# Three single-bank score buffers in place of two, for both kinds of scores, with exponentials of 512 columns

### What does this kernel compute?

```python
xn = layernorm(x)
c_kv = xn @ W_dkv.T
q = (xn @ W_dq.T @ W_uq.T)                       # 16 heads
q_lat = einsum("bhtd,hdl->bhtl", q, k_eff)       # k_eff from W_dq, W_uq, W_uk
attn = softmax(causal(q_lat @ c_kv.T / sqrt(16)))
y = (attn @ c_kv) @ v_eff                        # v_eff from W_uv, W_o, per head
x = x + y
h = layernorm(x) @ weight @ aux_weight1 @ aux_weight2
out = x + tanh(h + bias)
```

### Which lines change?

The eight PSUM banks are divided anew: `st_ps` has three banks instead of four, `s_ps` three instead of two. Each transposed bank is signalled, exponentiated and freed by itself, so there are ten exponentials of 512 columns in a step where there were five of 1024. A bank v of the transposed scores waits for exponential v-3, a unit of the plain scores for the maxima of the unit three before. In VectorE's queue `remainder` of steps 0 and 1 stands after unit 5 instead of 6, and `add_bias` after unit 7 instead of 8. The tile `nm` is widened from 48 to 128 columns (the rest zero), and its transpose with it. The one-time products of the start use other banks of the two tensors.

```diff
+BANKS = 2 * PAIRS
+DEEP = 3
...
-        scrap = sb("scrap", [P, 2, T], BF16)
-        nm = sb("nm", [P, 2, 3, NM], BF16)
+        scrap = sb("scrap", [P, DEEP, T], BF16)
+        nm = sb("nm", [P, 2, P], BF16)
...
-        st_ps = pb("st_ps", [P, 2, 2, T])
-        s_ps = pb("s_ps", [P, 2, T])
+        st_ps = pb("st_ps", [P, DEEP, T])
+        s_ps = pb("s_ps", [P, DEEP, T])
...
-                    wait_apart(sp, st_full, (4 * k - 2 + s) * PAIRS, sp_passed)
+                    wait_apart(sp, st_full, (4 * k - 2 + s) * BANKS, sp_passed)
...
-                nc.gpsimd.tensor_scalar(nm[:, i, 0], m, -1.0, 1.0, ALU.mult, ALU.mult).then_inc(neg, 1)
+                nc.gpsimd.tensor_scalar(nm[:, i, 0:NM], m, -1.0, 1.0, ALU.mult, ALU.mult).then_inc(neg, 1)
...
-                act.wait_ge(st_full, n * PAIRS + (u + 1))
-                wait(act, pv_ok, n - 1 + (u + 2) // PAIRS)
-                nc.scalar.activation(probs[p_slot(par, s, 0, u)][:], st_ps[:, (s + u) % 2, :, :], ACT.Exp,
-                                     scale=SCALE).then_inc(exp_ok, 1)
+                for b in range(2):
+                    v = n * BANKS + 2 * u + b
+                    act.wait_ge(st_full, v + 1)
+                    wait(act, pv_ok, n - 1 + (u + 2) // PAIRS)
+                    nc.scalar.activation(probs[p_slot(par, s, 0, u)][:, b, :], st_ps[:, v % DEEP, :], ACT.Exp,
+                                         scale=SCALE).then_inc(exp_ok, 1)
...
-                        scrap[:, i % 2, at:at + w], s_ps[:, i % 2, at:at + w], causal[:, T - w:T], 1.0, MASKED,
+                        scrap[:, (n * UNITS + i) % DEEP, at:at + w], s_ps[:, (n * UNITS + i) % DEEP, at:at + w], causal[:, T - w:T], 1.0, MASKED,
...
-                    if a and s < 2 and i == 6:
+                    if a and s < 2 and i == 5:
...
-                    if d and s > 1 and i == 8:
+                    if d and s > 1 and i == 7:
...
-                    last = nc.tensor.transpose(sh_bf[0:3 * NM, 0:P],
-                                               nm[:, (s + 1) % 2].rearrange("p i m -> p (i m)"), ident_b[:])
+                    last = nc.tensor.transpose(sh_bf[:, 0:P], nm[:, (s + 1) % 2], ident_b[:])
...
-                wait(pe, exp_ok, n * PAIRS + (u - 1))
                 for b in range(2):
-                    to = st_ps[:, (s + u) % 2, b, :]
+                    v = n * BANKS + 2 * u + b
+                    wait(pe, exp_ok, v - (DEEP - 1))
+                    to = st_ps[:, v % DEEP, :]
...
-                last.then_inc(st_full, 1)
+                    last.then_inc(st_full, 1)
...
-                wait(pe, s_read, n * UNITS + (i - 1))
+                wait(pe, s_read, n * UNITS + (i - (DEEP - 1)))
                 for hh, j, at in unit_parts(i):
                     h = HQ * q + hh
-                    last = mm(s_ps[:, i % 2, at:at + P * (j + 1)], qs[to][0:ROWS, h, P * j:P * (j + 1)],
+                    last = mm(s_ps[:, (n * UNITS + i) % DEEP, at:at + P * (j + 1)], qs[to][0:ROWS, h, P * j:P * (j + 1)],
                               ks[to][0:ROWS, h, 0:P * (j + 1)], start=True, stop=True)
...
-                pe.wait_ge(exp_ok, n * PAIRS)
+                pe.wait_ge(exp_ok, n * BANKS)
```

More of the change, by code:

```diff
@@ L266, in heads_bank @@
             if known(b) and b == 0:
-                return (st_ps[:, 0, 0, :], st_ps[:, 0, 1, :], st_ps[:, 1, 0, :], s_ps[:, 1, :])[p]
+                return (st_ps[:, 0, :], st_ps[:, 1, :], st_ps[:, 2, :], s_ps[:, 1, :])[p]
             return pv_ps[:]
@@ L353, in prelude @@
             def prelude():
-                for t in (wk, wv, wq, ident, ident_b, causal, after):
+                for t in (wk, wv, wq, ident, ident_b, causal, after, nm):
                     nc.gpsimd.memset(t[:], 0.0)
@@ L407, in negate @@
                 wait_apart(pool, s_read, n * UNITS + UNITS, passed)
-                nc.gpsimd.tensor_scalar(nm[:, i, 0], m, -1.0, 1.0, ALU.mult, ALU.mult).then_inc(neg, 1)
+                nc.gpsimd.tensor_scalar(nm[:, i, 0:NM], m, -1.0, 1.0, ALU.mult, ALU.mult).then_inc(neg, 1)
                 pool.wait_ge(neg, n * 5 + 1)
-                nc.gpsimd.tensor_tensor(nr[:, i, 0], m, nm[:, i, 0], ALU.add).then_inc(neg, 1)
+                nc.gpsimd.tensor_tensor(nr[:, i, 0], m, nm[:, i, 0:NM], ALU.add).then_inc(neg, 1)
                 wait_apart(pool, neg, n * 5 + 2, passed)
-                nc.gpsimd.tensor_scalar(nm[:, i, 1], nr[:, i, 0], -1.0, 1.0, ALU.mult, ALU.mult)\
+                nc.gpsimd.tensor_scalar(nm[:, i, NM * 1:NM * 2], nr[:, i, 0], -1.0, 1.0, ALU.mult, ALU.mult)\
                     .then_inc(neg, 1)
                 pool.wait_ge(neg, n * 5 + 3)
-                nc.gpsimd.tensor_tensor(nr[:, i, 1], nr[:, i, 0], nm[:, i, 1], ALU.add).then_inc(neg, 1)
+                nc.gpsimd.tensor_tensor(nr[:, i, 1], nr[:, i, 0], nm[:, i, NM * 1:NM * 2], ALU.add).then_inc(neg, 1)
                 wait_apart(pool, neg, n * 5 + 4, passed)
-                nc.gpsimd.tensor_scalar(nm[:, i, 2], nr[:, i, 1], -1.0, 1.0, ALU.mult, ALU.mult)\
+                nc.gpsimd.tensor_scalar(nm[:, i, NM * 2:NM * 3], nr[:, i, 1], -1.0, 1.0, ALU.mult, ALU.mult)\
                     .then_inc(neg, 1)
@@ L626, in prelude @@
                 dve.wait_ge(consts, 1)
-                prep(0, gqk[:], st_ps[0:L, 0, 0, 0:L])
-                prep(1, wk[L:P, :], st_ps[L:P, 0, 1, 0:C])
-                prep(2, wv[L:P, :], st_ps[L:P, 1, 0, 0:C])
+                prep(0, gqk[:], st_ps[0:L, 0, 0:L])
+                prep(1, wk[L:P, :], st_ps[L:P, 1, 0:C])
+                prep(2, wv[L:P, :], st_ps[L:P, 2, 0:C])
                 for p in range(4):
@@ L634, in prelude @@
                 low0(3)
-                prep(3, m1T[:], st_ps[:, 1, 1, :].rearrange("p (t c) -> p t c", t=CT))
+                prep(3, m1T[:], s_ps[:, 2, :].rearrange("p (t c) -> p t c", t=CT))
                 prep(4, wf[:], s_ps[:, 0, :].rearrange("p (t c) -> p t c", t=CT))
@@ L683, in prelude @@
                 for c in range(CT):
-                    last = mm(st_ps[0:L, 0, 0, 0:L], wuq[:, c, :], wuk[:, c, :], start=c == 0, stop=c == CT - 1)
+                    last = mm(st_ps[0:L, 0, 0:L], wuq[:, c, :], wuk[:, c, :], start=c == 0, stop=c == CT - 1)
                 last.then_inc(prep_mm, 1)
                 pe.wait_ge(prep_out, 1)
-                mm(st_ps[L:P, 0, 1, 0:C], gqk[:], wdq[:], start=True, stop=True).then_inc(prep_mm, 1)
+                mm(st_ps[L:P, 1, 0:C], gqk[:], wdq[:], start=True, stop=True).then_inc(prep_mm, 1)
                 for c in range(CT):
-                    last = mm(st_ps[L:P, 1, 0, 0:C], wuv[:, c, :], woT[:, c, :], start=c == 0, stop=c == CT - 1)
+                    last = mm(st_ps[L:P, 2, 0:C], wuv[:, c, :], woT[:, c, :], start=c == 0, stop=c == CT - 1)
                 last.then_inc(prep_mm, 1)
@@ L700, in prelude @@
                     for c in range(CT):
-                        last = mm(st_ps[:, 1, 1, C * m:C * (m + 1)], wa1[:, c, P * m:P * (m + 1)], w1T[:, c, :],
+                        last = mm(s_ps[:, 2, C * m:C * (m + 1)], wa1[:, c, P * m:P * (m + 1)], w1T[:, c, :],
                                   start=c == 0, stop=c == CT - 1)
```

### What does the profiler show before the change?

The page is one execution under the profiler, slowest core; times in us unless marked ns, Lnnn a source line. Parts: engine busy times, 40 slices in busy tenths (PEclk is TensorE's granted clock), DMA queues, the critical chain, the costliest instruction groups (busy, mean ns, idle before and its releaser), DMA issues.

```text
span 1614.3 us, 34758 instructions
## 1 busy us (share of the span) xinstructions
PE 1533.7 (95%) x11802; PEld 902.6 (56%) x11802; DVE 1185.1 (73%) x5070; ACT 1034.2 (64%) x1441; POOL 691.5 (43%) x1484
## 2 busy tenths in 40 slices
PE   6999999999999999999999999999999999999995
PEld 3455555555555555555555555555555555565553
DVE  5777777777777777777777777777777777777771
ACT  2666666666666666666666666666666666666653
POOL 2344444444444444444443444443435443445332
PEclk8999999999999999999999999999999999999997
DMA  6234333333333333333333333243334243333220
GB/s 163 83 91 112 92 101 101 99 94 106 92 103 99 98 101 100 97 95 108 91 109 93 97 97 113 84 116 93 93 100 111 81 119 91 96 101 92 75 68 27
DMA packets 171316, 156.70 MB, mean 97 GB/s; under 512 B 21830, under 2 KB 171142, under 8 KB 171142
## 3 DMA queue, kind: packets, MB, share of 16 engines
q1 hardware_dynamic: 171142, 154.50, 33.9%
HBM read 35.32 MB, written 16.78 MB: 32 GB/s over the span
## 4 chain that ended last, share of the span: by engine, by line
PE 76%; DVE 16%; issue 4%; ACT 3%; POOL 1%; DMA 0%; SPq 0%; POOLq 0%; DVEq 0%
PE pv_ps L817 18%; PE s_ps L800 16%; PE st_ps L787 13%; DVE scrap L593 9%; PE pv_ps L767 7%; PE st_ps L782 5%; PE sh_ps L738 4%; PE pv_ps L719 3%; PE sh_ps L742 3%; DVE qrest L580 2%; PE sh_ps L734 2%; PE sh_ps L750 2%; DVE yb L606 2%; PE sh_ps L745 1%; DVE hb L616 1%
## 5 line engine op out<-in xcount | busy, mean ns | idle before, releaser
L593 DVE CUSTOM_DVE_ANT_0 scrap<-s_ps,causal 128x512 bf16<-128x512 f32 (+3 forms) x2048 | 905.0, 485 | 370.2 <-PE s_ps L800 366.2
L498 ACT ACTIVATE probs<-st_ps 128x1024 f32<-128x1024 f32 x640 | 653.6, 1021 | 222.3 <-PE st_ps L787 219.4
L800 PE MATMUL s_ps<-ks,qs 96*128 96x512 bf16 (+3 forms) x2048 | 479.9, 303 | 49.5 <-DVE mx L593 39.1
L787 PE MATMUL st_ps<-qs,ks 99*128 99x512 bf16 (+3 forms) x2048 | 442.7, 299 | 0.0
L782 PE MATMUL st_ps<-after,ident_b 128*128 128x256 bf16 (+1 forms) x1280 | 322.0, 252 | 0.6 <-ACT probs L498 0.6
L800 PEld LDWEIGHTS s_ps<-ks,qs 96*128 96x128 bf16 x2048 | 175.0, 97 | 235.0 <-DVE mx L593 144.2
L817 PE MATMUL pv_ps<-probs,vv 128*32 128x512 f32 (+3 forms) x4096 | 302.2, 435 | 1.7 <-ACT probs L498 1.1
L787 PEld LDWEIGHTS st_ps<-qs,ks 99*128 99x128 bf16 x2048 | 200.9, 98 | 119.6 <-issue 31.1
L426 POOL TENSOR_TENSOR x<-x,yb 128x256 f32<-128x256 f32 x128 | 92.8, 725 | 396.2 <-DVE yb L606 396.2
L817 PEld LDWEIGHTS pv_ps<-probs,vv 128*32 128x32 f32 x4096 | 125.8, 109 | 199.7 <-issue 176.5
L503 ACT ACTIVATE yT<-pv_ps 128x512 f32<-128x512 f32 x128 | 76.4, 597 | 196.1 <-PE pv_ps L817 196.1
(11 more groups left out here) (102 smaller groups left out, 1555.2 us busy)
## 6 DMA issues: line engine op xcount, KB each, us to landing
qs<-qpart SPq DMA_DIRECT2D x384, 128.0 KB, 2.4
ks<-kpart SPq DMA_DIRECT2D x384, 128.0 KB, 2.4
xin<-x SPq DMA_DIRECT2D x32, 512.0 KB, 3.6
x<-x SPq DMA_DIRECT2D x32, 512.0 KB, 4.1
out<-xo SPq DMA_DIRECT2D x64, 256.0 KB, 2.3
qs<-nmT SPq DMA_DIRECT2D x128, 12.0 KB
wa<-w_a SPq DMA_DIRECT2D x2, 256.0 KB, 3.5
woT<-w_oT SPq DMA_DIRECT2D x1, 256.0 KB, 3.3
```

What stands on the lines that cost most here:

```text
L498: nc.scalar.activation(probs[p_slot(par, s, 0, u)][:], st_ps[:, (s + u) % 2, :, :], ACT.Exp, scale=SCALE).then_inc(exp_ok, 1)
L593: last = nc.vector.tensor_tensor_reduce(scrap[:, i % 2, at:at + w], s_ps[:, i % 2, at:at + w], causal[:, T - w:T], 1.0, MASKED, ALU.add, A ...
L787: last = mm(to[:, at:at + T - P * j], ks[par][0:K_ST, h, P * j:P * (j + 1)], qs[par][0:K_ST, h, P * j:], start=False, stop=True, skip_grou ...
L800: last = mm(s_ps[:, i % 2, at:at + P * (j + 1)], qs[to][0:ROWS, h, P * j:P * (j + 1)], ks[to][0:ROWS, h, 0:P * (j + 1)], start=True, stop= ...
```

### How long did it take before?

| | before |
|---|---|
| time, median of 3 (lowest, highest) | 1617.5 us (1616.1, 1617.6) |
| profiled execution, its span | 1616.15 us, 1614.3 us |
| TensorE (PE) busy | 1533.7 us, 95% |
| VectorE (DVE) busy | 1185.1 us, 73% |
| ScalarE (ACT) busy | 1034.2 us, 64% |
| GpSimd (POOL) busy | 691.5 us, 43% |
| granted TensorE clock, mean | 0.991 of full speed |

### What happened to the run time?

Faster: a run takes 6.3% less time than it did.

| | before | after |
|---|---|---|
| time, median of 4 (lowest to highest) | 1617.55 us (1616.1 to 1617.61) | 1515.36 us (1513.48 to 1516.09) |
| ratio to before | 1 | 0.9368, 95% interval 0.9352 to 0.9385 |
| TensorE busy | 1533.7 us, 95% | 1479.1 us, 98% |
| VectorE busy | 1185.1 us, 73% | 1175.8 us, 78% |
| ScalarE busy | 1034.2 us, 64% | 1041.6 us, 69% |

The granted clock is 0.989 after and 0.991 before, so the clock has no part in it.

The account below looks back on a forecast made before the run. The prediction took TensorE to set the end, held up by VectorE. From 1617 us it took 60 for the third `s_ps` bank and added 15 for waits on three `st_ps` banks: 1572 us, range 1540 to 1606.

Parts of the forecast that it names:

- The third bank gives 60 us: Plain scores' ring `s_ps`: TensorE writes unit i while unit i-2 is still read; 60 of the 144 us wait come back.
- "I count nothing" for the two earlier VectorE pieces: VectorE's queue: the earlier `remainder` and `add_bias` free `pv_ps` sooner; counted as nothing.
- "I count nothing" for the wider maxima transpose: TensorE's transpose of the maxima, widened: one matmul in a step, counted as nothing.
- Split exponentials cost ScalarE 110 us busy: ScalarE's exponentials in two halves: 640 x 0.17 = +110 us busy, 64% to about 72%, mostly off the path.
- Three `st_ps` banks cost 15 us: Transposed scores' ring: where ScalarE first does copies or a tanh, TensorE waits for a pair's second bank, about 15 us.
- The way to the other side: ScalarE's queue delays the second bank 0.25 us in half of 640 pairs: +80 against -60, 1637 us; chance of slower 0.11.

### Why was the prediction wrong?

The kernel went from 1617.5 to 1515.4 us, a gain of 102 us; 45 us had been forecast (1572 us, 1540 to 1606).

**Main cause of the outcome.** TensorE set the end and was held up by VectorE: its weight loads for the plain scores waited 144.2 us for maxima before and 23.1 us after, and VectorE's share of the chain that ended last fell from 16% to 2%. Not one cause but three make the gain. The largest part comes from the third bank of plain scores: with that ring put back to two banks and all else kept, the kernel took 1573.4 us, 58 us more. The other two parts are VectorE's order, 35 us (1550.6 us with both pieces put back), and the wide maxima tile, 25 us (1540.0 us with the narrow tile put back). The prediction had the first part and set the other two to nothing, and these two are what it missed.

**The third bank gives 60 us: the mechanism right, the size close by luck.** It measured 58 us, and the wait for maxima is what it took away: with two banks put back the weight loads waited 129.1 us for them and the matmuls 29.1 us, with three 23.1 us and nothing that shows. That VectorE, at about 75% load, can keep up was right as well. But the 60 was picked between the matmuls' 39 and the weight loads' 144 us without a working, and neither wait reads as time: 106 us less of the one and 29 us less of the other were worth 58 us.

**"I count nothing" for the two earlier VectorE pieces: the first failed step.** The prediction said that `pv_ps` comes free sooner and gave no reason why that should be worth nothing. Alone in the kernel before, the moves gave 27 us (1591.0 us). By the length of the steps in the trace both pieces have a part, an estimated 16 us for `add_bias` and 12 for `remainder`. Behind unit 6 there stood 0.69 + 0.25 + 0.42 = 1.36 us of VectorE work between two units of maxima, and TensorE stopped 0.91 us there. With the piece moved it stops 0.23 and 0.75 us, so these stops are not what `remainder`'s move took away. The step is 0.19 us shorter all the same, and what is gone is the wait of the next projection, whose weights go in when `remainder` has emptied `pv_ps`: 13.7 us in 61 stops before, none after. Beside the third bank the moves give 35 us, and by two paths. The larger is `add_bias`: with `add_bias` alone put back the kernel took 1537.7 us, 22 us more. ScalarE stood 59.5 us in all for the biased sums before its tanh, instead of 6.1. The exponentials queued behind that tanh came late, and TensorE's weight loads of the mask products stood 40.6 us for them instead of 10.0, the matmuls 21.3 us instead of 0.6. The other 13 us are `remainder`'s, and the projection's wait for `pv_ps` measures them: 13.8 us with both pieces put back, none with `add_bias` alone put back.

**"I count nothing" for the wider maxima transpose: the second failed step.** With 48 columns put back the kernel took 1540.0 us. From the matmul ahead of the narrow one to the one behind it took 0.48 us, against 0.28 us with 128 columns, in about three quarters of the steps, and 0.61 against 0.51 us in the rest. That is an estimated 22 us over 128 steps, against 24.7 measured. One matmul in a step was counted as nothing; its own duration hardly changes (0.24 against 0.22 us), and its price lay in the distance to its neighbours on both sides. The Trainium skill, "TensorEngine Tiling (Array Packing)", Key Properties, says that "Changing tiling mode (not just tile) drains the TensorE". The trace fits it as far as the extra distance belongs to the narrow matmul and leaves with it; whether the 48 columns select such a mode no row shows, so the cause inside TensorE stays open.

**Split exponentials cost ScalarE 110 us busy: over-sized.** The group grew from 653.6 to 695.1 us, 41 us, and ScalarE's whole busy time from 1034.2 to 1041.6 us, 7 us. Two exponentials of about 0.6 us each that follow one another mostly take 1.08 or 1.09 us together, not 1.19. The Trainium skill, "ScalarE: Activation LUTs", What ACT_TABLE_LOAD costs, says that back-to-back activations overlap by about 93 ns; here two of 0.597 us in 1.09 us make 0.10 us, in agreement. That the cost is off the path was right where it was tried: with the exponentials alone split in the kernel before, over four banks, the kernel took 1617.2 us, a ratio of 0.9996 (0.9986 to 1.0006).

**Three `st_ps` banks cost 15 us: not isolated, but of that order.** The wait is there: TensorE's weight loads stand 10.0 us in 37 stops for exponentials in the changed kernel, and stood once, 0.9 us, in the kernel before. Two differences bound the cost loosely. The three parts put back one by one add up to 58 + 35 + 25 = 118 us, 16 us more than the whole gain. And with the two moves alone the kernel before took 1591.0 us, the changed kernel with two banks of plain scores 1573.4 us. Between them lie the split, the three `st_ps` banks and the wide tile, together worth 18 us; if the tile gives its 25 us there too, the other two cost 7 us. Both differences take the parts as adding up, which no run shows. No run had four `st_ps` banks beside three `s_ps` banks, as all eight banks are in use, and none had three in the kernel before. That this ring can hold TensorE up is shown by the late `add_bias`: up to 1.4 us at a time.

**The way to the other side**, a slower kernel at 1637 us through late exponentials, did not come. Its mechanism exists, and the early `add_bias` keeps it small: TensorE's weight loads wait 10.0 us for exponentials with it and 40.6 us without.

In short, the sum had its largest term about right and set two small-looking ones to nothing. Together these hold some 50 to 60 us, and the forecast was 57 us short of the gain.

### What carries over to other kernels?

When two engines exchange tiles through a short ring, look at the order of the side work in the reader's queue as well as at the depth of the ring: here two pieces placed one unit earlier gave 27 us without and 35 us with the third bank. Follow a moved piece through the other queues: one VectorE piece a unit earlier let ScalarE's tanh go, then its exponentials, then TensorE, for 22 us. Price a small matmul by the distance from its forerunner to its follower, and not by its own duration.

### What did the runs show of the hardware?

- A transpose with 48 weight columns among matmuls with 128 took 0.20 us more from neighbour to neighbour than one padded with zeros to 128 columns (0.48 against 0.28 us) in three quarters of the steps, 0.10 us more (0.61 against 0.51 us) in the rest; the kernel took 24.7 us longer with 128 of them. Its own record differs by 0.02 us, and its weight load by 0.004 us (99 against 95 ns).
- Two exponentials of 512 columns from PSUM, back to back, mostly took 1.08 to 1.09 us, one of 1024 columns 1.02 us. Splitting them cost the kernel before nothing that can be measured (ratio 0.9996, 0.9986 to 1.0006).
- With four banks between TensorE and ScalarE a tanh 0.6 us late stopped no matmul; with three banks one 0.88 us late stopped a matmul 0.64 us, once in a batch.
